# Landmark softmax scores computed in both orientations by row tiles, with the maximum subtracted by a product

## The edit

Scores are computed twice. In the first orientation (landmarks on partitions) they serve for the maximum alone: eight units, each two products of 32 rows (a row tile of four heads) and 512 keys, and one reduction over both. The maxima are transposed and put, by a mask `pick`, into two rows of each 32-row group (`shift`). In the second orientation (keys on partitions) the scores of 128 keys and four heads are accumulated in PSUM with a product of ones and `shift`, which adds the negative maximum; ScalarE exponentiates straight into `enT`. Denominators come from a product of ones with `enT` in column strips, into bank 7, and go through a copy and two more transposes beside the values. The transposes of exponents, their copies and `en` are gone. The next turn's normalization (or the routing) runs behind the maxima.

```diff
--- before.py
+++ after.py
@@ -790,20 +790,28 @@
         qlm = sb("c_qlm", [P, H, LM])
         kx = sb("c_kx", [P, PAIRS, LM])
         ke = sb("c_ke", [P, PAIRS, LM])
-        en = sb("c_en", [P, 2, T])
         enT = sb("c_enT", [P, TB, H * LM])
         nvT = sb("c_nvT", [P, 4, LM])
-        nm = sb("c_nm", [P, PAIRS])
-        nden = sb("c_nden", [P, PAIRS])
-        nrec = sb("c_nrec", [P, PAIRS])
+        denT = sb("c_denT", [P, 4, LM])
+        nmax = sb("c_nmax", [P, 2, PAIRS])
+        spread = sb("c_spread", [P, P])
+        shift = sb("c_shift", [P, 2, P])
+        pick = sb("c_pick", [P, 2])
+        ones = sb("c_ones", [P, P])
+        nrec = sb("c_nrec", [P, 2, 4])
         credit = sb("c_credit", [P, 2])
     D0, D1, D2, D3 = (g.bank(2 * i, 2) for i in range(4))
     s8, mu8, ss8, v8, rstd8, kmx, ksum, krec = (sm[:, i, :] for i in range(8))
     tiles = lambda ap: ap.rearrange("p (n c) -> p n c", c=P)
     KPS = g.ps[:, 0:PAIRS * LM].rearrange("p (n c) -> p n c", c=LM)
     LGPS = g.bank(1)[:, 0:TB * E]
-    NVPS = g.ps[:, 0:4 * LM].rearrange("p (i n) -> p i n", i=4)
+    NVPS = g.bank(6)[:, 0:4 * LM].rearrange("p (i n) -> p i n", i=4)
+    DENPS = g.bank(7)[:, 0:4 * LM].rearrange("p (i n) -> p i n", i=4)
+    MTPS = g.bank(6)[:, 0:P]
     NORM_LINKS = 6
+    MAXU = [(i, half, jj) for i in range(2) for half in range(2) for jj in range(2)]
+    EXPU = [(tp, jj) for tp in range(TB // 2) for jj in range(2)]
+    rows = lambda j: slice(32 * j, 32 * j + 32)
 
     with nc.Block() as block:
 
@@ -893,41 +901,57 @@
                 link(nc.vector.reduce_sum(ksums, kT[:, :].rearrange("p (n c) -> p n c", n=LM), AX.X))
                 nc.vector.tensor_scalar(kl[:, :], ksums, float(LM) / T, None, ALU.mult).then_inc(sem("c_landmarks"), 1)
 
-                dve.wait_ge(sem("c_K_ps"), at(b, 1, 1))
-                link(nc.vector.reduce_max(kmx, KPS, AX.X))
-                nc.vector.tensor_tensor(kx[:, :, :], KPS, over_last(kmx, LM), ALU.subtract).then_inc(sem("c_kx"), 1)
-                for p in range(PAIRS):
-                    dve.wait_ge(sem("c_n_ps"), at(b, PAIRS, p + 1))
-                    nc.vector.reduce_max(nm[:, p:p + 1], (D1, D2)[p % 2], AX.X, negate=True).then_inc(sem("c_nm"), 1)
-                    if p == 0:
+                for u, (i, half, jj) in enumerate(MAXU):
+                    dve.wait_ge(sem("c_n_ps"), at(b, len(MAXU), u + 1))
+                    nc.vector.tensor_reduce(nmax[:, half, 4 * i + 2 * jj:4 * i + 2 * jj + 2],
+                                            (D1, D2)[jj].rearrange("p (j n) -> p j n", j=2), AX.X, ALU.max, negate=True)\
+                      .then_inc(sem("c_nm"), 1)
+                    if u == 1:
+                        dve.wait_ge(sem("c_K_ps"), at(b, 1, 1))
+                        link(nc.vector.reduce_max(kmx, KPS, AX.X))
+                        nc.vector.tensor_tensor(kx[:, :, :], KPS, over_last(kmx, LM), ALU.subtract)\
+                          .then_inc(sem("c_kx"), 1)
+                    if u == 5:
                         dve.wait_ge(sem("c_ke"), at(b, 1, 1))
                         link(nc.vector.reduce_sum(ksum, ke[:, :, :], AX.X))
                         link(nc.vector.reciprocal(krec, ksum))
                         nc.vector.tensor_tensor(g.KS[:, bass.ds(b * PAIRS, PAIRS), :], ke[:, :, :],
                                                 over_last(krec, LM), ALU.mult).then_inc(sem("c_K"), 1)
-                    elif p < 7 and more:
-                        norm(b + 1, p - 1)
-                    elif p < 7:
-                        router(p - 1)
-                dve.wait_ge(sem("c_en"), at(b, PAIRS, PAIRS))
-                link(nc.vector.reciprocal(nrec[:, :], nden[:, :]))
+                dve.wait_ge(sem("c_nm"), at(b, len(MAXU), len(MAXU)))
+                by_half = lambda half: nmax[:, half, :].rearrange("p (i j) -> p i j", i=2)
+                nc.vector.tensor_tensor(spread[:, :].rearrange("p (j x) -> p x j", x=32)[:, 0:2, :],
+                                        by_half(0), by_half(1), ALU.min).then_inc(sem("c_spread"), 1)
+                dve.wait_ge(sem("c_max_T"), at(b, 1, 1))
+                nc.vector.tensor_tensor(shift[:, :, :], MTPS.unsqueeze(1).broadcast_to([P, 2, P]),
+                                        over_last(pick[:, :], P), ALU.mult).then_inc(sem("c_shift"), 1)
+                for part in range(6):
+                    if more:
+                        norm(b + 1, part)
+                    else:
+                        router(part)
 
                 dve.wait_ge(sem("c_nv"), at(b, 1, 1))
                 nc.vector.tensor_tensor(nvT[:, :, :], NVPS, over_last(g.mask4[:, :], LM), ALU.mult)\
                   .then_inc(sem("c_nvT"), 1)
                 dve.wait_ge(sem("c_nv_ps"), at(b, 1, 1))
+                link(nc.vector.reciprocal(nrec[:, :, :], g.bank(6)[:, 2 * P:4 * P]
+                                          .rearrange("p (r j x) -> p r j x", r=2, x=32)[:, :, :, 0]))
                 for r in range(2):
                     for i in range(2):
                         half = slice(LM * i, LM * i + LM)
-                        src = g.bank(1)[half, r * P:(r + 1) * P].rearrange("p (j c) -> p j c", j=4)
+                        src = g.bank(6)[half, r * P:(r + 1) * P].rearrange("p (j c) -> p j c", j=4)
                         c = (2 * r + i) * HD
                         dst = g.NV[half, bass.ds(b * PAIRS, PAIRS), :].rearrange("p (j r) d -> p j r d", r=2)
-                        by = nrec[half, :].rearrange("p (j r) -> p j r", r=2)[:, :, r]
                         nc.vector.tensor_tensor(dst[:, :, r, :], src[:, :, c:c + HD],
-                                                by.unsqueeze(2).broadcast_to([LM, 4, HD]), ALU.mult)\
+                                                nrec[half, r, :].unsqueeze(2).broadcast_to([LM, 4, HD]), ALU.mult)\
                           .then_inc(sem("c_nv_kept"), 1)
                 link.end()
 
+            nc.vector.memset(spread[:, :], 0.0).then_inc(sem("c_const"), 1)
+            nc.vector.memset(ones[:, :], 1.0).then_inc(sem("c_const"), 1)
+            nc.vector.reduce_sum(pick[:, :], g.ident[:, :].rearrange("p (j x) -> p x j", x=32)[:, 0:2, :], AX.X)\
+              .then_inc(sem("c_const"), 1)
+            dve.wait_ge(sem("c_const"), 3)
             dve.wait_ge(sem("c_dens0"), 16)
             nc.vector.reciprocal(dens[:, 0, :], dens[:, 0, :]).then_inc(sem("c_recs"), 1)
             dve.wait_ge(sem("c_dens1"), 16 * (B - 1))
@@ -989,24 +1013,19 @@
                 act.wait_ge(sem("c_kx"), at(b, 1, 1))
                 act.activation(ke[:, :, :], kx[:, :, :], ACT.Exp).then_inc(sem("c_ke"), 1)
 
-                def transposed_out(p):
-                    act.wait_ge(sem("c_enT_ps"), at(b, PAIRS, p + 1))
-                    act.activation(enT[:, :, p * P:(p + 1) * P], tiles(D3), ACT.Copy).then_inc(sem("c_enT"), 1)
-
-                for p in range(PAIRS):
-                    act.wait_ge(sem("c_nm"), at(b, PAIRS, p + 1))
-                    if p >= 2:
-                        act.wait_ge(sem("c_enT_ps"), at(b, PAIRS, p - 1))
-                    act.activation(en[:, p % 2, :], (D1, D2)[p % 2], ACT.Exp, bias=nm[:, p:p + 1],
-                                   accum_out=nden[:, p:p + 1]).then_inc(sem("c_en"), 1)
-                    if p >= 1:
-                        transposed_out(p - 1)
-                    if p == 4 and more:
+                for w, (tp, jj) in enumerate(EXPU):
+                    act.wait_ge(sem("c_eT_ps"), at(b, len(EXPU), w + 1))
+                    dst = enT[:, 2 * tp:2 * tp + 2, 8 * LM * jj:8 * LM * (jj + 1)]
+                    act.activation(dst.rearrange("p t (j n) -> p j t n", j=2),
+                                   (D1, D2)[jj].rearrange("p (j t n) -> p j t n", j=2, t=2), ACT.Exp)\
+                       .then_inc(sem("c_eT"), 1)
+                    if w == 5 and more:
                         keep_x(b + 1)
-                    if p == 2 and not more:
+                    if w == 3 and not more:
                         act.wait_ge(sem("r_gx"), 1)
                         act.activation(g.gates[:, :, :], g.gx[:, :, :], ACT.Exp).then_inc(sem("r_exp"), 1)
-                transposed_out(PAIRS - 1)
+                act.wait_ge(sem("c_den"), at(b, 1, 1))
+                act.activation(denT[:, :, :], DENPS, ACT.Copy).then_inc(sem("c_denT"), 1)
                 if more:
                     keep_xn(b + 1)
 
@@ -1035,56 +1054,81 @@
                 rows_times(nc, D3, xT, g.wqkv1[:, 2 * P:3 * P]).then_inc(sem("c_v_ps"), 1)
                 rows_times(nc, g.bank(1), xT, g.wgT[:, :]).then_inc(sem("c_lg"), 1)
 
-                def n_scores(p):
-                    if p >= 2:
-                        pe.wait_ge(sem("c_en"), at(b, PAIRS, p - 1))
-                    wide(nc, (D1, D2)[p % 2], qlm[:, 2 * p:2 * p + 2, :].rearrange("p h n -> p (h n)"), kT[:, :])\
-                        .then_inc(sem("c_n_ps"), 1)
+                def max_scores(u):
```

(97 more changed lines are left out.)

## What the kernel has to compute

```python
def _L1_attn_ref(x, W_attn, W_proj):          # B, T, C = 4, 1024, 128; nh = 16 heads of hs = 8; nL = 64 landmarks
    q, k, v = jnp.split(x @ W_attn, 3, axis=-1)
    q, k, v = (heads(q), heads(k), heads(v))
    q_l = _landmarks(q, nL)                    # means of T // nL = 16 tokens
    k_l = _landmarks(k, nL)
    L = jax.nn.softmax(jnp.einsum('bhtd,bhld->bhtl', q, k_l), axis=-1)
    P = _iterative_inv(jax.nn.softmax(jnp.einsum('bhld,bhmd->bhlm', q_l, k_l), axis=-1))
    N = jax.nn.softmax(jnp.einsum('bhld,bhtd->bhlt', q_l, k), axis=-1)
    y = L @ (P @ (N @ v))
    ...

x = L0_attn_z
xn = _layernorm(x, axis=-1)
s = _L0_attn_ref(xn, ...)
g = _silu(_L0_ffn_ref(xn, ...))
x = x + s * g
xn = _layernorm(x, axis=-1)
s = _L1_attn_ref(xn, L1_attn_W_attn, L1_attn_W_proj)
g = _silu(_L1_ffn_ref(xn, ...))
x = x + s * g
return x
```

## Where the time went without the edit

| | |
|---|---|
| time, median of 3 | 1823.13 us (1822.92 to 1823.78) |
| the profiled execution | 1822.58 us, span 1820.8 us |
| PE (TensorE) busy | 1417.2 us, 78% |
| DVE (VectorE) busy | 1124.7 us, 62% |
| ACT (ScalarE) busy | 838.7 us, 46% |
| mean granted TensorE clock | 0.882 of full |

### Its profile

How to read it: one execution, slowest core, us unless ns; L and a number is a source line. 1 busy time by engine, 2 the same in 40 slices (tenths; PEclk the granted TensorE clock), 3 DMA queues, 4 the chain that set the end, 5 groups by cost and what they waited for, 6 DMA issues and landing times. The chain is left out here.

```text
span 1820.8 us, 29680 instructions
## 1 busy us (share of the span) xinstructions
PE 1417.2 (78%) x10657; PEld 687.4 (38%) x10657; DVE 1124.7 (62%) x1712; ACT 838.7 (46%) x1020; POOL 207.1 (11%) x216
## 2 busy tenths in 40 slices
PE   3564999999999999999993788775179678688870
PEld 2440222222222222222221455444079455455550
DVE  4777888788878878888832655453034688311115
ACT  2340266666666666666683434440012365422223
POOL 2210000000000000000000100027710000033332
PEclk9775599999999999999996889997579699889995
DMA  3756241101111111111002110001100000122204
GB/s 94 233 181 170 78 142 35 48 12 40 40 41 40 40 38 40 39 40 40 7 7 64 35 35 12 12 1 35 51 11 3 17 19 15 51 75 75 74 23 141
DMA packets 78328, 97.93 MB, mean 54 GB/s; under 512 B 11316, under 2 KB 47628, under 8 KB 77156
## 3 DMA queue, kind: packets, MB, share of 16 engines
q1 hardware_dynamic: 73580, 87.44, 17.2%
q0 software_dynamic: 4608, 8.65, 1.5%
HBM read 46.27 MB, written 49.37 MB: 53 GB/s over the span
## 5 line engine op out<-in xcount | busy, mean ns | idle before, releaser
L544 DVE TENSOR_REDUCE b_mx<-psum 128x1 f32<-128x512 f32 x1024 | 644.4, 684 | 101.3 <-PE psum L621 99.2
L589 ACT ACTIVATE b_exp_ring<-psum 128x1024 f32<-128x1024 f32 x512 | 500.4, 1022 | 227.1 <-PE psum L652 226.4
L621 PE MATMUL psum<-b_k,b_q 96*128 96x512 bf16 x1024 | 375.6, 406 | 30.1 <-DVE b_v L533 27.3
L652 PE MATMUL psum<-b_q,b_k 96*128 96x512 bf16 x1024 | 309.2, 386 | 10.2 <-issue 8.5
L635 PE MATMUL psum<-b_exp_ring,b_v 128*32 128x512 f32 x2048 | 275.9, 611 | 17.7 <-ACT b_acc L581 17.4
L621 PEld LDWEIGHTS psum<-b_k,b_q 96*128 96x128 bf16 x1024 | 99.9, 99 | 367.8 <-DVE b_mx L544 249.3
L652 PEld LDWEIGHTS psum<-b_q,b_k 96*128 96x128 bf16 x1024 | 97.6, 99 | 119.5 <-ACT b_exp_ring L589 26.0
L1275 PE MATMUL psum<-i_x,i_aq 64*64 64x64 f32 x1536 | 61.8, 227 | 72.3 <-issue 70.7
L1603 DVE TENSOR_TENSOR e_y<-psum,e_b 128x512 f32<-128x512 f32 (+1 forms) x24 | 13.3, 555 | 155.0 <-PE psum L1652 155.0
L1623 ACT ACTIVATE e_hT<-psum,e_b 128x358 f32<-128x358 f32 (+1 forms) x96 | 52.2, 559 | 103.7 <-PE psum L1642 96.0
L1642 PE MATMUL psum<-e_xT,e_w 128*128 128x358 f32 (+1 forms) x192 | 78.9, 558 | 23.2 <-issue 11.8
(11 more groups left out here) (260 smaller groups left out, 1526.7 us busy)
## 6 DMA issues: line engine op xcount, KB each, us to landing
b_q<-q_ops SPq DMA_DIRECT2D x16, 600.0 KB
q_ops<-a_q SPq DMA_DIRECT2D x36, 256.0 KB, 3.5
k_ops<-a_k SPq DMA_DIRECT2D x36, 256.0 KB, 3.6
b_k<-k_ops SPq DMA_DIRECT2D x16, 576.0 KB
x_disp<-b_zeros SPq DMA_DIRECT2D x13, 320.0 KB
e_x<-x_disp SPq DMA_DIRECT2D x8, 516.0 KB
v_ops<-a_vs SPq DMA_DIRECT2D x4, 1024.0 KB, 5.5
b_v<-v_ops SPq DMA_DIRECT2D x16, 256.0 KB
```

Of the source, the lines that this page charges most:

```text
L544: nc.vector.reduce_max(mx[:, block:block + 1], bank, AX.X)\
L589: act.activation(ex[:, n % E_RING, :, :], g.bank(b, 2).rearrange("p (h t) -> p h t", h=2), ACT.Exp, scale=ATT_SCALE).then_inc(sem("b_exp_d ...
L621: nc.tensor.matmul(g.bank(n % MAX_BANKS), q[s][:, h, t * P:(t + 1) * P], k[s][:, h, half * BANK:(half + 1) * BANK], start=True, stop=True)\
L652: last = nc.tensor.matmul(g.bank(4 + 2 * (u % 2) + i), k[s][:, h, kb * P:(kb + 1) * P], q[s][:, h, half * BANK:(half + 1) * BANK], start=T ...
```

## Expected

A chain between engines set the batch's time before; after the maxima and shift, TensorE binds. Terms sum to 37.1 us against 39.75, saving 2.6 us a batch, 10.6 us in four: 1814 us, range 1796 to 1848.

## On the chip

Change in run time: +0.79%.

| | before | after |
|---|---|---|
| time, median of 10 | 1823.03 us (1813.03 to 1824.58) | 1836.46 us (1829.28 to 1845.7) |
| the profiled execution's span | 1820.8 us | 1834.2 us |
| mean granted TensorE clock | 0.882 | 0.863 |
| PE / DVE / ACT busy | 1417.2 / 1124.7 / 838.7 us | 1441.7 / 1128.3 / 804.8 us |

The ratio of after to before is 1.0079, 95% interval [1.0055, 1.0102]: slower, by about 0.8%. The range of the prediction (1796 to 1848 us) holds the time, but the direction is wrong: 1814 us was forecast.

The account below looks back on a forecast made before the run.

Parts of the forecast that it names:

- The turn is a chain between engines, and the transposes and copies of exponents leave it: In the rewritten stage no engine is saturated; eight passes through maximum, exponential, transposes and copy go, 1.01 us of ScalarE per copy.
- At full clock a turn saves 2.6 us: From first landmark score through value product, a batch takes 37.1 us against 39.75; 10.6 us saved in four batches.
- Two row tiles run at once, so 64 products of 256 columns take 13.7 us: In the second set of scores on TensorE, each product takes 0.43 us, and 64 take 13.7 us if two tiles overlap.
- the rival, tiles that do not overlap: Two row tiles of 128 columns do not overlap; scores cost up to 13.7 us more a batch, 1867 us; slower overall 0.36.
- The gap around the shift may lower the clock, denser work behind it may raise it in the next projections; these cancel: TensorE's clock may fall in the exponential phase and rise in the next projections; the two were let cancel, no net cost.
- The strongest way to be slower: Non-overlapping row tiles in the scores give 44 us in all, 1867 us; half by low clock, about 1840; slower overall 0.36.

## Looking back

### Why the prediction was wrong

**The main cause.** TensorE ran the rewritten stage at a lower clock. Its mean granted clock in the four turns was 0.88 to 0.93 before the change and 0.71 to 0.77 after, and the stage went from 211.66 to 227.47 us, 15.8 us more, which is the whole loss. The clock has two levels here, 1.2 and 2.4 GHz (0.50 and 1.00 in the profile). In the second turn after the change it stood at 0.63 on average during the maxima and at 0.50 for the first four exponential units (each two blocks of 128 keys in two row tiles), which took 2.6 us each; the units at 1.00 took 1.46 us.

**That the clock is the cause, not the new work, is shown.** With scratch products of 128 rows added and nothing removed, the kernel went to 0.9914 of the kernel before; unedited, on the same chip, the changed kernel took 1.0044 of it. In one trace with these products, two neighbouring turns of the same loop took 57.64 us at a mean clock of 0.82 and 48.04 us at 1.00. Over whole executions, clock and time go together: with 128-row scratch products the granted clock was 0.886 to 0.892 and the median 1797.78 us, with 32-row ones 0.871 to 0.885 and 1815.06 us, unedited 0.862 to 0.875 and 1822.57 us.

**That few rows have a part in it is shown too.** The kernel before the change, with its score products cut from 128 rows to the 32 that matter, took 1878.9 us, ratio 1.0355: same products, same columns, same waits, and the median product went from 592 to 1056 ns. In the profiled execution with 128-row scratch products, the clock fell in the maxima of two turns, just behind the first two units, which have 32-row tiles and no scratch products; with these two units on all 128 rows as well, it fell in the maxima of no turn. The same scratch products on 32 rows instead of 128 gave 1.0008 in place of 0.9914, but they also left more idle time (0.90 and 0.93 us in a turn's maxima), so this pair alone would not show it.

Point by point:

- *The turn is a chain between engines, and the transposes and copies of exponents leave it.* Right. ScalarE's work in a turn fell from about 24 to 15 us.
- *At full clock a turn saves 2.6 us.* About right. The part of a turn from the first landmark score to the end of the value and denominator products was 39.75 us by the prediction's reading of before and was forecast at 37.1 us. With 128-row scratch products in it, it took 36.1 us in the turn at full clock. There the projections ran at full clock too (eight records in 3.70 us, 6.15 us in the second turn before), so that the whole turn took 48.04 us, against 51.4 to 54.1 us before.
- *Two row tiles run at once, so 64 products of 256 columns take 13.7 us.* Right, and a little better: two units, 16 products, took 2.91 us at full clock, so 64 take 11.6 us; the next unit, on the other rows, probably overlaps as well. The Trainium skill says on the page "TensorEngine Tiling (Array Packing)", section "Key Properties", that different tiles can execute in parallel; this trace agrees. By the rival, tiles that do not overlap, one product of 0.43 us after the other, the 16 would have taken 6.9 us.
- *The gap around the shift may lower the clock, denser work behind it may raise it in the next projections; these cancel.* **This is the step that failed**: the clock's cost was put at nothing. The part forecast at 37.1 us took 44.4 us in the second turn after the change (1077.05 to 1121.47 us). The loss: the maxima, from the making of the landmark operand `qlm` to `spread`, took 21.32 us there, and 18.33 us in a full-clock turn with scratch products; the exponentials, from the shift's to the values' copy, 24.60 and 18.90 us. Together 8.7 us in this turn. The gain in the projections: eight of their records took 5.40 us after and 6.15 us before, 0.75 us:

```profile
1060.66 6.15 PE L227 MATMUL psum<-c_xT,wqkv 128*128 128x512 f32 x8 [1.11 <-ACT c_xT L977]
```

It did not cancel. By turns, with the turns at full clock from the trace with 128-row scratch products, 227.47 us against 48.04 x 3 + 46.56 = 190.7 us: some 37 us went to the low clock, an estimate, as the first turn has work of its own, and as the clock was low in the projections before the change too. The 21 us that the full clock would have saved of the 211.66 us before could not cover that.
- *Its reason was half right.* The gap around the shift did what the prediction feared. In the second turn after the change the clock was back at 1.00 from about 1092.5 us, TensorE stood idle for 2.67 and 0.52 us around the shift, the clock fell at about 1096.0 us, and four exponential units took 10.50 us at 0.50. In the two profiled executions of the changed kernel it fell in this wait or within 1 us behind it in six of eight turns, and in the other two it was low already; with 128-row scratch products in the wait it fell there in none of four. What the prediction did not have is the fall in the maxima: at about 1078.8 us, less than 2 us into them, with TensorE busy without a gap since 1068.25 us. In the trace with 128-row scratch products, the second turn's maxima had a clock of 0.68 over 26.67 us of which TensorE was busy all 26.67 us. TensorE's busy time alone did not tell its clock in these traces.
- *The strongest way to be slower: tiles that do not overlap; half of that by a low clock, about 1840 us.* The tiles do overlap; the low clock is what happened, at 1836.46 us. That the number is so near is partly luck: the 1840 us charge the clock to the exponential scores alone, about 6.9 us in a turn, while the second turn lost 5.7 us from the shift on and 3.0 us in the maxima. It was given as an aside and is no term of the sum.

The Trainium skill, page "TensorE: Matmul & The Clock Gate", section "What's actually happening", says that the default state is throttled and that activity releases the throttle. These traces show both levels, 0.50 and 1.00. But four exponential units ran for 10.50 us at 0.50 with TensorE busy all the time, so being busy was not enough here.

**What stays open.** How much of the low clock in the changed kernel comes from partial rows and how much from TensorE's waits, for the maxima and around the shift, was not separated: 32-row scratch products, which fill part of the waits, still brought a turn at 0.96 and one at 0.68, and their interval [0.998, 1.0036] overlaps with the unedited kernel's [1.0016, 1.0072]. No run put all 128 rows into the exponential phase's products. With the scores of the maxima alone on all rows, the clock there was 1.00 and held through the exponentials' row tiles in three of the four turns, but the wait before the transpose of `spread` was shorter as well (1.53 us in the second turn in place of 2.67), and the kernel took 1.0053 of before: the doubled products made the maxima 21.46 us long.

### What to carry to other kernels

Splitting a product into row tiles saves TensorE columns and can cost its clock: where the tiles stand alone for many microseconds, or behind a wait, price the stage at the low level as well, and take that as a scenario with a term of its own; here the clock's cost, put at nothing, was about 7 us in a turn. Read the granted clock by stretches of a turn, at both levels, before explaining a loss by the instructions; two turns of one loop with different clocks give the price directly. Where TensorE waits anyway, work on all rows in the waits, even useless work, may cost less than the clock that it keeps; here it was worth 0.9914 against 1.0044.

### What the runs showed of the hardware that was not expected

- A product of 32 rows is as long as one of 128 rows at the same clock (587 and 592 ns at the shortest), and the stage that used it, in the kernel before with nothing else changed, had a clock of 0.58 to 0.66 in place of 0.88 to 0.93.
- In the changed kernel, 10.50 us of row tiles ran at 0.50 with TensorE busy all the time; the same four units, behind 128-row scratch products, ran at 1.00 in 6.02 us. In the changed kernel the clock rose at about 1109.6 us, during the first products that use all rows of the array (four strips of 32 columns, from 1107.05 us), and then stayed at 1.00 through further exponential units that alternate with such products.
- The unedited kernel's turns differed by up to 7.8 us in one execution (51.35 and 59.12 us), and its ten times by 20.8 us (1814.16 to 1834.99), more than those of the kernel before beside it (1808.12 to 1822.77). Why one turn keeps the clock and the next, with the same instructions, does not is not shown.
